# Query projection of two pairs moved into the preceding pair's turn, queries normalised ahead of the key split

## The edit

For even pairs p + 2 the query projection is issued one turn earlier, behind the query transposes and ahead of the output projection of pair p - 1; the low part of its weights, the squares, sums and norms of the queries follow. Every turn now ends with the squares, sums and norms of the queries of pair p + 2. DVE normalises the queries of pair p + 1 ahead of the key split rather than behind it.

```diff
--- before.py
+++ after.py
@@ -499,15 +499,16 @@
                 ahead = cur and p + 2 < NPAIR
                 if prv:
                     output_norms(p - 1)
+                if ahead:
+                    low_queries(p + 2)
                 if prv and p + 1 < NPAIR:
                     low_weights(p + 1, 3, 1)
                 if ahead:
                     low_weights(p + 2, 0, 1)
-                if nxt and (p + 1) % 2 == 0:
-                    query_norms(p + 1)
+                if p < 0:
+                    query_norms(0)
                 if ahead:
                     low_weights(p + 2, 1, 1)
-                    low_queries(p + 2)
                 if nxt:
                     key_norms(p + 1)
                 if cur:
@@ -518,7 +519,7 @@
                     low_weights(p + 2, 2, 1)
                 if cur:
                     gated_low(p, 1)
-                if p + 2 < NPAIR and p % 2:
+                if p + 2 < NPAIR:
                     query_norms(p + 2)
 
             ln_rstd_of(3)
@@ -770,8 +771,8 @@
                     for j in range(TB):
                         scores_relu(p, 0, j)
                 if nxt:
-                    if (p + 1) % 2 == 0:
-                        queries_out(p + 1)
+                    if p < 0:
+                        queries_out(0)
                     keys_out(p + 1)
                 if prv:
                     norm_tanh(p - 1)
@@ -1181,10 +1181,13 @@
                 if cur:
                     square(p, 0, 1)
                 if nxt:
-                    if (p + 1) % 2 == 0:
-                        query_sums(p + 1)
+                    if p < 0:
+                        query_sums(0)
+                    else:
+                        queries_normalised(p + 1)
                     keys_low(p + 1)
-                    queries_normalised(p + 1)
+                    if p < 0:
+                        queries_normalised(0)
                 if prv:
                     output_factor(p - 1)
                     add_head(p - 1, 0)
@@ -1714,7 +1717,6 @@
                     project_keys(p + 1)
                     project_queries(p + 1)
                 elif nxt:
-                    project_queries(p + 1)
                     project_keys(p + 1)
                 if cur and not nxt:
                     keep_warm(5, XB)
@@ -1730,6 +1732,8 @@
                         project_gates(p + 1)
                     key_squares(p + 1)
                     transpose_queries(p + 1)
+                if cur and p + 2 < NPAIR:
+                    project_queries(p + 2)
                 if prv and (nxt or not cur):
                     project_out(p - 1, 1)
                 if cur:
```

## The program it belongs to

```python
qg = _split_heads(tokens @ Wqg)          # 16 heads, DK = 64 query + DV = 128 gate columns
kv = _split_heads(tokens @ Wkv)
queries, gates = (qg[..., :DK], qg[..., DK:])
keys, values = (kv[..., :DK], kv[..., DK:])
queries, keys, values = (l2norm(queries), l2norm(keys), l2norm(values))
sim = jnp.einsum('bhid,bhjd->bhij', queries, keys)
r = 1.0 / (jnp.exp(ls_iaw) + 1.0)[None, :, None, None]
attn = jnp.square(jax.nn.relu(1.0 - r * (1.0 - sim)))
aggr = jnp.einsum('bhij,bhjd->bhid', attn, values)
out = tanh_norm(aggr) * jnp.tanh(jax.nn.silu(gates))
out = out * jnp.exp(ls_hws)[None, :, None, None]
out = out.transpose(0, 2, 1, 3).reshape(tokens.shape[0], tokens.shape[1], H * DV)
return out @ Wo
```

## Baseline

| | before |
|---|---|
| time, median of 3 runs | 288.25 us (288.1 to 289.13) |
| profiled execution: its time | 288.7 us |
| profiled execution: span of the slowest core | 286.6 us |
| busy PE / DVE / ACT / POOL, page (span 284.9 us) | 258.3 / 210.8 / 162.5 / 138.1 us |
| chain that ended last, page | PE 52%, DVE 22%, issue 10%, POOL 9% |

### Profiler output for the unedited kernel

How to read it: one execution, slowest core, us unless ns; L and a number is a source line. 1 busy time by engine, 2 the same in 40 slices (tenths; PEclk the granted TensorE clock), 3 DMA queues, 4 the chain that set the end, 5 groups by cost and what they waited for, 6 DMA issues and landing times.

```text
span 284.9 us, 4918 instructions; the slowest of 8 cores (281.9 to 286.6 us)
## 1 busy us (share of the span) xinstructions
PE 258.3 (91%) x1677; PEld 220.9 (78%) x1677; DVE 210.8 (74%) x512; ACT 162.5 (57%) x328; POOL 138.1 (48%) x150
## 2 busy tenths in 40 slices
PE   7799899999999978989997978989969989898895
PEld 6587586866687857878996977988959979797684
DVE  7698977877657897368699488597895895946553
ACT  8528268787642443378674591683843847665242
POOL 8442750005011289558674692855946829161300
PEclk9999869999999997999997995999969999999998
DMA  6928750000122234000022030040030000000001
GB/s 154 287 74 168 147 124 3 1 0 2 45 87 55 113 129 141 28 0 0 2 83 84 0 101 31 2 166 0 8 124 0 3 0 2 0 0 0 2 0 39
DMA packets 7400, 15.73 MB, mean 55 GB/s; under 512 B 1168, under 2 KB 4112, under 8 KB 7376
## 3 DMA queue, kind: packets, MB, share of 16 engines
q1 hardware_dynamic: 7376, 15.42, 18.6%
HBM read 12.80 MB, written 0.26 MB: 46 GB/s over the span
## 4 chain that ended last, share of the span: by engine, by line
PE 52%; DVE 22%; issue 10%; POOL 9%; ACT 3%; DMA 2%; SPq 1%; DVEq 0%; POOLq 0%; ACTq 0%
PE psum L1678 9%; PE psum L1246 6%; PE psum L1523 5%; PE psum L1277 4%; PE psum L1704 4%; PE psum L1358 3%; DVE attn L1070 3%; PE psum L1339 3%; DVE kst L1077 3%; PE psum L1380 3%; DMA U<-in_wqk 2%; PE psum L1536 2%; PE psum L1257 2%; DVE big_lo L1028 2%; POOL ninv L488 2%
## 5 line engine op out<-in xcount | busy, mean ns | idle before, releaser
L709 ACT ACTIVATE relu<-psum,bias,scale 128x256 f32<-128x256 f32 x64 | 31.8, 568 | 6.9 <-PE psum L1665 5.2
L445 POOL TENSOR_TENSOR w_lo<-w_raw,w_hi 128x512 fp32r<-128x512 f32 (+1 forms) x24 | 29.3, 1233 | 12.1 <-DVE w_hi L1010 12.1
L1678 PE MATMUL psum<-attn,vsb 128*128 128x256 f32 x128 | 34.5, 419 | 0.0
L909 DVE CUSTOM_DVE_ANT_0 xn<-psum,maskrow 128x512 f32<-128x512 f32 (+1 forms) x64 | 27.4, 487 | 6.3 <-PE psum L1339 5.8
L1070 DVE TENSOR_TENSOR attn<-relu 128x512 f32<-128x512 f32 x32 | 27.6, 869 | 4.3 <-ACT relu L709 4.1
L1678 PEld LDWEIGHTS psum<-attn,vsb 128*128 128x128 f32 x128 | 26.4, 216 | 3.6
L618 ACT ACTIVATE U<-psum 128x512 f32<-128x512 f32 (+1 forms) x48 | 22.0, 528 | 11.0 <-PE psum L1363 11.0
L480 POOL TENSOR_TENSOR kvinv<-kvss,expo 128x8 f32<-128x8 f32 x8 | 13.1, 1636 | 29.4 <-DVE kvss L1117 29.4
L495 POOL TENSOR_TENSOR g_lo<-gated,g_hi 128x256 fp32r<-128x256 f32 x16 | 12.9, 804 | 19.7 <-ACT g_hi L757 19.3
L1136 DVE TENSOR_TENSOR gated<-psum,gate 128x256 f32<-128x256 f32 x16 | 6.8, 424 | 19.0 <-ACT agg L751 19.0
L751 ACT ACTIVATE agg<-psum 128x256 f32<-128x256 f32 x16 | 6.1, 384 | 22.3 <-PE psum L1678 22.2
(11 more groups left out here) (233 smaller groups left out, 801.5 us busy)
## 6 DMA issues: line engine op xcount, KB each, us to landing
w_raw<-in_wb SPq DMA_DIRECT2D x8, 896.0 KB, 5.0
ffn_raw<-in_w SPq DMA_DIRECT2D x3, 768.0 KB, 8.5
kpair<-U SPq DMA_DIRECT2D x9, 128.0 KB, 3.1
qs<-U SPq DMA_DIRECT2D x9, 128.0 KB, 3.5
qw_raw<-in_wq SPq DMA_DIRECT2D x4, 256.0 KB, 5.1
xres<-in_x SPq DMA_DIRECT2D x2, 256.0 KB, 3.1
U<-in_wqk SPq DMA_DIRECT2D x2, 256.0 KB, 6.1
U<-in_consts SPq DMA_DIRECT2D x2, 128.0 KB, 5.4
```

What stands on the lines that cost most here:

```text
L445: pool.tensor_tensor(w_lo[p % 2][:, at], w_raw[p % 2][:, at], w_hi[p % 2][:, at].bitcast(F32), ALU.subtract).then_inc(w_lo_set, 1)
L709: act.activation(relu[hh][:, j, :], bank[SIM_BANKS[j // 2]][:, (j % 2) * OWN:(j % 2 + 1) * OWN], ACT.Relu, bias=bias[p % 2][:, j, hh:hh + ...
L909: last = dve.tensor_tensor_reduce(masked[:, (3 * n + j) % 2, c:c + w], bank[to][:, c:c + w], maskrow[:, S - w:S], 1.0, -3.0e38, ALU.add, A ...
L1678: last = pe.matmul(bank[AGG_BANKS[hh]][:, 0:OWN], vsb[p % 2][:, j, hh, :], attn[hh][:, j, :], start=(j == 0), stop=(j == TB - 1))
```

## Measured

The edit cost 3.0% of the run time.

| | before | after |
|---|---|---|
| time, median | 288.69 us (288.1 to 290.11, 4 runs) | 296.96 us (296.59 to 299.2, 4 runs) |
| ratio to before, 95% interval | | 1.0295 [1.023, 1.036] |
| profiled execution, span of the slowest core | 286.6 us | 294.3 us |
| mean granted clock by core, profiled execution | 0.949 to 0.970 | 0.933 to 0.947 |
| TensorE's waits ahead of the query transposes, slowest core, 127 us to the end of the loop | 8.6 us in 6 | 14.2 us in 7 |

The change made the kernel 2.95% slower, by 8.3 us. All of it lies in the loop of attention B (last row). Some runs fall into a slower state of the chip; ratios and intervals compare fast runs alone, while medians take in all runs (with the projection moved and DVE's old order two of four runs were slow, and the fast ones took 291.5 and 293.32 us).

The account below looks back on a forecast made before the run. TensorE, 91% busy, was taken to wait only at the query transposes. Three pairs of turns at 1.05 + 0.4 us plus a quarter of 1.4 us give +5.4 us; less 1 us, +4.4, likeliest +3.7: 292.0 us, range 287.0 to 297.0.

Parts of the forecast that it names:

- Transposes are where TensorE waits, and the odd turns' wait grows to 2.5 us: Attention B, ahead of the query transposes: TensorE's wait for DVE in odd turns grows from 0.68 us to 2.5 us.
- The projection adds about 1.05 us to TensorE's path in each of three turns: Behind even turns' transposes: twelve matmuls cost 1.42 us, only 0.35 us is idle there, so about 1.05 us is added.
- The pow of the query norms, now at the end of every turn, costs 1.0 us in odd turns, less 0.6 us for the query sums: +0.4 us: Odd turns: GpSimd's query pow delays the output norms' pow 1.0 us, DVE saves about 0.6 us; net +0.4 us.
- Normalising ahead of the key split leaves DVE's sum as it is: DVE ahead of the transposes: the new order leaves its total work unchanged, since the transposes wait for both parts.
- That order gains 1 us in the first turn: DVE in the first turn: normalising queries ahead of the key split gains 1 us where DVE waits for the keys.
- Risk of the slow aggregation, a quarter of 1.4 us in each of three turns: Odd turns, behind the longer wait: aggregation may run slowly, up to 1.4 us more, counted at a quarter.
- Some of the delay will be hidden: Whole loop: some delay will be hidden, so +4.4 us in full becomes about +3.7 us as likeliest.

## Review

### Why the prediction was wrong in size: the direction held, 3.7 us were forecast and 8.3 us measured

Main cause of the measured outcome: TensorE's clock. The matmuls of the query projection were what kept TensorE at work in front of the query transposes of the odd turns. Taken out there, and with DVE's queries-first order making the transposes later, TensorE stands still for 2.69 us in each of turns 1 to 5 (before: 0.68 us in turns 3 and 5, 0.92 to 1.36 us in turn 1, 2.57 us in turns 2 and 4), the granted clock mostly falls to 0.50 for a while (1.2 for 2.4 GHz), and the work behind the transposes runs slowly. This makes up 3.9 of the 8.7 us by which the loop of attention B grew in the profiled executions. The rest is work: 2.9 us of projection on TensorE's path, 1.0 us of later transposes, and 0.9 us for the output projection, which the new order on DVE starts 0.22 us later in the four turns without the projection. Spare matmuls put into the waits of turns 1 to 5 alone took the changed kernel from 296.96 to 289.71 us; that gives back also what the kernel before loses to the clock, 4.12 us in its own tails.

Both parts of the change cost. The move with DVE's old order took 293.12 us; by the medians 4.4 of the 8.3 us are the move and 3.8 us the order, and the interval of that kernel's ratio (1.0058 to 1.0217 of before) makes the split a rough one. With the waits filled in both, the order is worth 3.3 us (289.71 against 286.38 us).

Point by point:

- *Transposes are where TensorE waits, and the odd turns' wait grows to 2.5 us.* The place is right, and the wait was 2.69 us on every core. The number came out partly by luck: with the move and DVE's old order the wait was 1.84 us, and the order, which was put at nothing, added 0.86 us.
- *The projection adds about 1.05 us to TensorE's path in each of three turns.* Nearly right: at full clock 0.71 us in turns 2 and 4 (stretch behind the transposes 9.06 for 8.35 us) and 1.44 us in turn 0, where nothing was idle (8.34 for 6.90 us), 2.9 us in all for 3.15 us. It was also right that place matters: with the projection issued ahead of the transposes the stretches behind them in turns 2 and 4 were 8.31 and 8.40 us, and the kernel took 294.3 us, though the stretches in front of the transposes grew by 2.5 us in all.
- *The pow of the query norms, now at the end of every turn, costs 1.0 us in odd turns, less 0.6 us for the query sums: +0.4 us.* Right as far as it goes: with the move and DVE's old order the output norms of turn 3 came 1.10 us later on core 4 (3.51 for 2.41 us behind the first similarities) and the key split 0.56 us later (6.57 for 6.01 us). But the multiply on the query norms behind it then took 0.16 us instead of 0.88 us, and the transposes of turns 3 and 5 came 0.16 us earlier than before.
- *Normalising ahead of the key split leaves DVE's sum as it is.* This step failed outright. How long a DVE instruction takes hangs on what GpSimd does beside it: in odd turns the multiply, which has both inputs in SBUF, took 1.22 us beside GpSimd's weight subtraction in the changed kernel, 0.88 us in the kernel before and 0.16 us with the move and the old order. From the last to the changed kernel the transposes of odd turns came 0.86 us later (9.05 to 9.91 us behind the first similarities), and the wait grew with them. With that subtraction held back the multiply took 0.15 us in odd turns, and the kernel 293.92 us.
- *That order gains 1 us in the first turn.* Wrong: DVE waited for the keys there only 0.20 us on four cores, 0.49 us on three and not at all on one, and its multiply took 1.25 us beside GpSimd where it had taken 0.48 to 0.93 us. The transposes came 8.42 us behind the first similarities for 8.40 us.
- *Risk of the slow aggregation, a quarter of 1.4 us in each of three turns.* The mechanism was right, and the size is the largest miss, 2.9 of the 4.6 us by which the forecast fell short: 3.9 us more were lost to the clock (4.12 us before, 8.06 us after) for 1.05 us, 4.2 us more in the odd turns. The prediction put a chance of one in four on what the trace before showed to happen each time: the wait of 2.57 us was followed by a slow stretch in both even turns on all eight cores, one of 0.68 us in none. It also counted the aggregation alone, while the inserted projection and the output projection ran slowly too (turn 2 took 11.60 us for 9.06 us behind its transposes). The Trainium skill (TensorE: Matmul & The Clock Gate, "What's actually happening") describes a clock that is at half rate by default and freed by activity; the trace agrees, 0.50 behind the waits and 1.00 in the turns where they were filled.
- *Some of the delay will be hidden.* The 0.7 us taken off for it had no row behind it, and the terms below add up to the measured growth without it.

With the measured sizes the sum is: projection 2.9, later transposes 1.0, clock 3.9, output projection 0.9, in all 8.7 us, as the loop grew in the profiled executions (125.8 to 134.5 us).

What stays open: why one stretch in five keeps its full-clock length behind the same 2.69 us on seven of the eight cores (turn 4 on cores 1, 3 and 4, turn 2 on cores 0, 5, 6 and 7), and why, in the two kernels with the projection moved and the waits of turns 1 to 5 filled, a wait of 0.50 us or 0.70 to 0.72 us in turn 6 was followed by the low clock on three and on five of the eight cores. Open is also what before would take with all its waits filled. Filling three of them gave 288.12 us, a ratio of 0.9973 [0.9945, 1.0001], while the transposes of turns 3 and 5 came later (10.17 for 9.21 us behind the first similarities).

### What to carry to other kernels

Before work is moved out of a stretch that "waits anyway", read what that work does for TensorE's clock: a wait costs its own length and then the slow matmuls behind it, here about 1.6 us on average for a wait of 2.7 us. Price it at its full size when the rows show it each time, and put movable matmuls inside the wait, not behind it (294.3 us for 296.96 us here). Two orders of the same instructions on DVE are not equal when GpSimd works beside them: here it paid to have those that read PSUM beside GpSimd's long operations and the short ones with two SBUF inputs elsewhere (3.3 us with the waits filled).

### What the runs showed that was not expected

- A multiply of 4 columns took 1.22 us on DVE beside a GpSimd subtraction of 512 columns, and 0.15 us without it; the key split with one PSUM input took 1.41 us for two either way.
- 20 matmuls of 256 columns that compute nothing of use, in each of five turns, made a kernel 7.3 us faster (296.96 to 289.71 us); in before, 46 of them in three turns made no difference that can be told (288.12 us for 288.76).
- In the two kernels with the projection moved and the waits of turns 1 to 5 filled, the wait of turn 6, of 0.50 us or of 0.70 to 0.72 us, was followed by the low clock on three and on five of the eight cores.
- The moved projection with DVE's old order and filled waits is 0.73% faster than before (0.9927 [0.99, 0.9953]), though the change as made is 2.95% slower.
